# Cross attention: the last key's value and output rows made once per batch, added in the output product per group

### Which function is being tuned?

```python
x = x + cross_attention(layernorm(x), ctx, ctx, W_Q, W_K, W_V, W_O)
x = x + self_attention(layernorm(x), ...)
x = x + mixture_of_experts(layernorm(x), ...)   # top 1 of 32 experts
# cross attention: x (128, 32, 256), ctx (128, 257, 256), 16 heads of 64, all fp32
q = einsum('bsm,hmk->bhsk', Q, W_Q)
k = einsum('bsm,hmk->bhsk', K, W_K)
v = einsum('bsm,hmv->bhsv', V, W_V)
attn = softmax(einsum('bhqk,bhsk->bhqs', q, k) / 8)
out = concat(einsum('bhqs,bhsv->bhqv', attn, v)) @ W_O
```

### What does the change do?

The preamble turns the last context row of all 128 batches, multiplies it with W_V (`v_last_t`) and each head's part of that with W_O (`w_last`), and stores the result, a table of 16 heads x 128 batches x 256, in DRAM (`wl_d`). A group loads its 128 rows of the table (`wlg`). In the batch loop only the column of the last key's probabilities is copied into `px`. Once per group `px` is turned and spread under a mask into `xp`, 128 rows (head, batch) by 256 tokens, and one fp32 product per half of the tokens adds `xp` times `wlg` to the output product, which now holds both halves in one PSUM bank. The split of W_Q and W_O in the preamble moves from VectorE to GpSimd, and W_Q is scaled in an operation of its own. The diff, without declarations and semaphores:

```diff
@@ -62,16 +62,18 @@
         mean_var = sb("mean_var", [P, KC, 2])
         rstd = sb("rstd", [P, KC, 1])
         cx = sb("c_last", [P, D])
-        cxs = sb("cxs", [P, 2, D], F32R)
-        turn = [ctx.enter_context(nc.psum_tensor(f"turn{i}", [P, 512], F32)) for i in range(3)]
-        wk_ps, x_ps = turn[0:2], turn[2]
+        cxt = sb("c_last_t", [P, KC, NB])
+        vlt = sb("v_last_t", [P, NP, NB])
+        wl = sb("w_last", [P, NP, KC, D])
+        turn = [ctx.enter_context(nc.psum_tensor(f"turn{i}", [P, 512], F32)) for i in range(8)]
+        wk_ps, x_ps, vl_ps, wl_ps = turn[0:2], turn[2], turn[3:5], turn[5:8] + turn[2:3]
 
         const_in, cx_in, x_ld = sem("const_in"), sem("cx_in"), sem("x_ld")
         w_in = [sem(f"w_in{i}") for i in range(4)]
-        cx_out = sem("cx_out")
-        w_hi = sem("w_hi")
+        cxt_full, cxt_ok, vl_full, vl_ok, wl_full, wl_act, wl_dve, wl_out, x_free = (
+            sem(n) for n in ("cxt_full", "cxt_ok", "vl_full", "vl_ok", "wl_full", "wl_act", "wl_dve", "wl_out", "x_free"))
+        wq_scaled, wq_hi, wo_hi = sem("wq_scaled1"), sem("wq_hi"), sem("wo_hi")
         wk_turned, wk_hi, wk_lo = sem("wk_turned"), sem("wk_hi"), sem("wk_lo")
-        cx_hi, cx_lo = sem("cx_hi"), sem("cx_lo")
         half_set, aggregated = sem("half_set"), sem("aggregated")
         moments, rstd_done = sem("moments"), sem("rstd_done")
         xn_done, x_turned, xnt_hi = sem("xn_done"), sem("x_turned"), sem("xnt_hi")
@@ -87,11 +89,11 @@
             sp.dma_start(wv[:, :], ins["wv"]).then_inc(w_in[2], 16)
             sp.dma_start(stage[:, 2, :].rearrange("p (j n) -> p j n", n=D),
                          ins["wo"].rearrange("(j p) n -> p j n", p=P)).then_inc(w_in[3], 16)
-            for half_no in range(2):
-                sp.wait_ge(cx_hi if half_no == 0 else cx_lo, 1)
-                sp.dma_start(scratch["cx"][half_no], fp(cxs[:, half_no, :])).then_inc(cx_out, 16)
-            sp.wait_ge(cx_out, 32)
-            sp.wait_ge(w_in[2], 16)
+            wl_rows = scratch["wl"].rearrange("(k s j) b d -> s j b k d", k=KC, s=2)
+            for n in range(NP):
+                sp.wait_ge((wl_act, wl_dve)[n % 2], n // 2 + 1)
+                sp.dma_start(wl_rows[n % 2, n // 2], wl[:, n]).then_inc(wl_out, 16)
+            sp.wait_ge(wl_out, 16 * NP)
 
         @block.gpsimd
         def _(pool):
@@ -100,28 +102,36 @@
             pool.wait_ge(moments, 1)
 
             pool.tensor_tensor(rstd[:, :, :], mean_var[:, :, 1:2], half[:, :, :], ALU.pow).then_inc(rstd_done, 1)
+            pool.wait_ge(wq_hi, 1)
+            pool.tensor_tensor(wq[:, 1, :], stage[:, 0, :], fp(wq[:, 0, :]), ALU.subtract)
+            pool.wait_ge(wo_hi, 1)
+            pool.tensor_tensor(wo[:, 1, :], stage[:, 2, :], fp(wo[:, 0, :]), ALU.subtract)
 
         @block.scalar
         def _(act):
             nc.scalar.dma_start(cx[:, :], ins["ctx"][:, LM, :]).then_inc(cx_in, 16)
             nc.scalar.dma_start(x_in[:, :, :], x_rows[0]).then_inc(x_ld, 16)
-            act.wait_ge(cx_in, 16)
-            nc.scalar.activation(cxs[:, 0, :], cx[:, :], ACT.Copy).then_inc(cx_hi, 1)
+            act.wait_ge(cxt_full, 1)
+            nc.scalar.activation(cxt[:, :, :].rearrange("p c b -> p (c b)"), x_ps[:, 0:KC * NB], ACT.Copy).then_inc(cxt_ok, 1)
             for p in range(NP):
                 act.wait_ge(wk_turned, p + 1)
                 nc.scalar.activation(wkt[:, 0, p, :], wk_ps[p % 2][:, 0:D], ACT.Copy).then_inc(wk_hi, 1)
-            act.wait_ge(w_in[0], 16)
-            nc.scalar.activation(wq[:, 0, :], stage[:, 0, :], ACT.Copy, scale=DK ** -0.5).then_inc(w_hi, 1)
+                if p == 1:
+                    act.wait_ge(w_in[0], 16)
+                    nc.scalar.activation(stage[:, 0, :], stage[:, 0, :], ACT.Copy, scale=DK ** -0.5).then_inc(wq_scaled, 1)
+                    act.wait_ge(wq_scaled, 1)
+                    nc.scalar.activation(wq[:, 0, :], stage[:, 0, :], ACT.Copy).then_inc(wq_hi, 1)
+                if p == 5:
+                    act.wait_ge(w_in[3], 16)
+                    nc.scalar.activation(wo[:, 0, :], stage[:, 2, :], ACT.Copy).then_inc(wo_hi, 1)
             act.wait_ge(x_turned, 1)
             nc.scalar.activation(xnt[:, 0], x_ps[:, :], ACT.Copy).then_inc(xnt_hi, 1)
-            act.wait_ge(w_in[3], 16)
-            nc.scalar.activation(wo[:, 0, :], stage[:, 2, :], ACT.Copy).then_inc(w_hi, 1)
+            for n in range(0, NP, 2):
+                act.wait_ge(wl_full, n + 1)
+                nc.scalar.activation(wl[:, n].rearrange("p k d -> p (k d)"), wl_ps[n % 4][:, :], ACT.Copy).then_inc(wl_act, 1)
 
         @block.vector
         def _(dve):
-            dve.wait_ge(cx_hi, 1)
-            dve.tensor_tensor(cxs[:, 1, :], cx[:, :], fp(cxs[:, 0, :]), ALU.subtract).then_inc(cx_lo, 1)
-
             dve.wait_ge(x_ld, 16)
             for c in range(KC):
                 dve.bn_stats(stats[:, c, :], x_in[:, c, :])
@@ -138,20 +148,40 @@
             for p in range(NP):
                 dve.wait_ge(wk_hi, p + 1)
                 dve.tensor_tensor(wkt[:, 1, p, :], wk_ps[p % 2][:, 0:D], fp(wkt[:, 0, p, :]), ALU.subtract).then_inc(wk_lo, 1)
-            for n, (w, i, k) in enumerate(((wq, 0, DK ** -0.5), (wo, 2, 1.0))):
-                dve.wait_ge(w_hi, n + 1)
-                dve.scalar_tensor_tensor(out=w[:, 1, :], in0=stage[:, i, :], scalar=k, in1=fp(w[:, 0, :]),
-                                         op0=ALU.mult, op1=ALU.subtract)
-                if n == 0:
-                    dve.wait_ge(xnt_hi, 1)
-                    dve.tensor_tensor(xnt[:, 1].rearrange("p c t -> p (c t)"), x_ps[:, :],
-                                      fp(xnt[:, 0]).rearrange("p c t -> p (c t)"), ALU.subtract)
+                if p in (3, 5):
+                    i = (p - 3) // 2
+                    dve.wait_ge(vl_full, i + 1)
+                    dve.tensor_copy(vlt[:, 4 * i:4 * i + 4, :].rearrange("p n b -> p (n b)"), vl_ps[i][:, :]).then_inc(vl_ok, 1)
+            dve.wait_ge(xnt_hi, 1)
+            dve.tensor_tensor(xnt[:, 1].rearrange("p c t -> p (c t)"), x_ps[:, :],
+                              fp(xnt[:, 0]).rearrange("p c t -> p (c t)"), ALU.subtract).then_inc(x_free, 1)
+            for n in range(1, NP, 2):
+                dve.wait_ge(wl_full, n + 1)
+                dve.tensor_copy(wl[:, n].rearrange("p k d -> p (k d)"), wl_ps[n % 4][:, :]).then_inc(wl_dve, 1)
 
         @block.tensor
         def _(pe):
+            def last_values(i):
+                pe.wait_ge(w_in[2], 16)
+                pe.wait_ge(cxt_ok, 1)
+                for n in range(4):
+                    at = (4 * i + n) * P
+                    for c in range(KC):
+                        mm = pe.matmul(vl_ps[i][:, n * NB:(n + 1) * NB], wv[:, c * H * DK + at:c * H * DK + at + P], cxt[:, c, :],
+                                       start=c == 0, stop=c == KC - 1)
+                mm.then_inc(vl_full, 1)
+
             pe.wait_ge(const_in, 16)
+            pe.wait_ge(cx_in, 16)
+            for c in range(KC):
+                mm = pe.transpose(x_ps[:, c * NB:(c + 1) * NB], cx[:, c * P:(c + 1) * P], ident[:, :])
+            mm.then_inc(cxt_full, 1)
             pe.wait_ge(w_in[1], 16)
             for p in range(NP):
+                if p == 4:
+                    last_values(0)
+                if p == 6:
+                    last_values(1)
                 if p >= 2:
                     pe.wait_ge(wk_lo, p - 1)
                 for c in range(KC):
@@ -162,6 +192,20 @@
                 for t in range(KC):
                     mm = pe.transpose(x_ps[:, c * GT + t * P:c * GT + (t + 1) * P], x_in[:, t, c * P:(c + 1) * P], ident[:, :])
             mm.then_inc(x_turned, 1)
+            pe.wait_ge(w_in[3], 16)
+            for j in range(NP // 2):
+                pe.wait_ge(vl_ok, j // 2 + 1)
+                if j == 1:
+                    pe.wait_ge(x_free, 1)
+                if j >= 2:
+                    pe.wait_ge(wl_act, j - 1)
+                    pe.wait_ge(wl_dve, j - 1)
+                for k in range(KC):
+                    for s in range(2):
+                        n, r, p = 2 * j + s, slice(s * DK, (s + 1) * DK), 2 * j + k
+                        mm = pe.matmul(wl_ps[n % 4][:, k * D:(k + 1) * D], vlt[r, p, :], stage[r, 2, p * D:(p + 1) * D], start=True, stop=True)
+                        if k == KC - 1:
+                            mm.then_inc(wl_full, 1)
 
 
 def cross_attention(nc, ins, wq, wkt, wv, wo, xnt, half, ident, scratch):
@@ -320,16 +363,10 @@
                             sp.sem_inc(passed_sp, 1)
                         sp.dma_start(xn[:, :, :], x_rows[bass.ds(g if last else g + 1, 1)].rearrange("g p c d -> p (g c) d")).then_inc(xn_in, 16)
 
-                        if first:
-                            sp.wait_ge(pad_set, 2)
-                        else:
-                            sp.wait_ge(*filled(g, ("u", GB - 1, KC - 1), 1))
-                        for t, part in enumerate((0, 0, 1)):
```

(108 more changed lines are left out.)

### What does the profiler show before the change?

How to read it: one execution, slowest core, us unless ns; L and a number is a source line. 1 busy time by engine, 2 the same in 40 slices (tenths; PEclk the granted TensorE clock), 3 DMA queues, 4 the chain that set the end, 5 groups by cost and what they waited for, 6 DMA issues and landing times. The chain is left out here.

```text
span 2233.4 us, 44973 instructions
## 1 busy us (share of the span) xinstructions
PE 1977.2 (89%) x13652; PEld 1709.7 (77%) x13652; DVE 1416.8 (63%) x3323; ACT 1174.1 (53%) x3007; POOL 680.7 (30%) x949
## 2 busy tenths in 40 slices
PE   4999999999999999989999999987799999977980
PEld 4878778788787878778787787876788888866870
DVE  5655656565565655656566565654589999965862
ACT  4655656565565655656566565654344544432320
POOL 0523315142241423315133241422233333420006
PEclk9999999999999999999999999999788999978995
DMA  3212112121121211212111121211300000106754
GB/s 128 68 49 58 52 39 71 44 63 47 49 65 36 75 44 54 57 39 70 46 56 57 39 71 43 64 48 43 124 29 28 28 31 31 33 13 202 253 188 150
DMA packets 108138, 149.98 MB, mean 67 GB/s; under 512 B 10634, under 2 KB 70933, under 8 KB 106888
## 3 DMA queue, kind: packets, MB, share of 16 engines
q1 hardware_dynamic: 100552, 135.24, 20.0%
q0 software_dynamic: 3072, 8.23, 1.2%
q10 hardware_dynamic: 4480, 6.09, 0.8%
HBM read 126.34 MB, written 23.33 MB: 67 GB/s over the span
## 5 line engine op out<-in xcount | busy, mean ns | idle before, releaser
L606 PE MATMUL u_bank<-pt,cs 128*128 128x512 f32 x1536 | 429.0, 401 | 7.2 <-ACT pt L399 5.6
L606 PE MATMUL s_bank<-ct,qu_high 128*128 128x258 f32 x2048 | 372.4, 305 | 34.9 <-DVE qu_low L489 32.4
L504 DVE TENSOR_REDUCE negmax<-s_bank 128x1 f32<-128x257 f32 x512 | 214.5, 421 | 287.1 <-PE s_bank L606 285.0
L606 PEld LDWEIGHTS s_bank<-ct,qu_high 128*128 128x128 f32 x2048 | 293.7, 195 | 70.5 <-DVE qu_low L489 38.8
L423 ACT ACTIVATE prob<-s_bank,negmax 128x257 f32<-128x257 f32 x512 | 244.4, 477 | 175.3 <-DVE negmax L504 170.9
L606 PEld LDWEIGHTS u_bank<-pt,cs 128*128 128x128 f32 x1536 | 278.8, 188 | 68.5 <-ACT ug L459 9.7
L362 POOL TENSOR_TENSOR prob<-prob,rinv 128x1028 f32<-128x1028 f32 x96 | 217.9, 2270 | 194.9 <-DVE rinv L508 194.9
L357 POOL TENSOR_TENSOR cs<-craw,cs 128x512 fp32r<-128x512 f32 x128 | 165.3, 1292 | 329.2 <-ACT cs L417 329.2
L459 ACT ACTIVATE ug<-u_bank 128x512 f32<-128x512 f32 x256 | 153.4, 599 | 186.4 <-PE u_bank L606 173.7
L606 PE MATMUL s_bank<-ct,qu_low 128*128 128x258 f32 x1024 | 210.3, 287 | 0.0
L489 DVE TENSOR_TENSOR pt<-pt_bank,pt 128x512 fp32r<-128x512 f32 x256 | 173.2, 677 | 26.9 <-ACT pt L399 26.9
(11 more groups left out here) (165 smaller groups left out, 3693.0 us busy)
## 6 DMA issues: line engine op xcount, KB each, us to landing
ct_raw<-in_ctx_t SPq DMA_DIRECT2D x128, 258.0 KB, 2.7
craw<-in_ctx SPq DMA_DIRECT2D x128, 256.0 KB, 2.6
w_expert<-in_w_gate SPq DMA_DIRECT2D x32, 256.0 KB, 3.3
w_expert<-in_w_up SPq DMA_DIRECT2D x32, 256.0 KB, 3.7
w_expert<-in_w_down SPq DMA_DIRECT2D x32, 256.0 KB, 3.9
buf_d<-zero SPq DMA_DIRECT2D x5, 1024.0 KB, 8.9
rows<-buf_d SPq DMA_DIRECT2D x32, 160.0 KB, 2.4
y_d<-y ACTq DMA_DIRECT2D x32, 160.0 KB, 3.3
```

Of the source, the lines that this page charges most:

```text
L504: dve.tensor_reduce(negmax[:, b % 2, r:r + 1], bank_of(("s", b, r))[:, 0:LK], AX.X, ALU.max, negate=True).then_inc(s_max, 1)
L606: mm = pe.matmul(out, w, m, start=first and i == 0, stop=last and i == len(terms) - 1)
```

### How fast was the old version?

| | |
|---|---|
| time, median of 3 runs | 2239.1 us (2233.32 to 2241.44) |
| profiled execution | 2235.24 us, span 2233.4 us |
| TensorE matmul (PE) busy | 1977.2 us, 89% |
| TensorE weight load (PEld) busy | 1709.7 us, 77% |
| VectorE (DVE) busy | 1416.8 us, 63% |
| ScalarE (ACT) busy | 1174.1 us, 53% |
| GpSimd (POOL) busy | 680.7 us, 30% |
| mean granted TensorE clock | 0.946 of full speed |

### What did the forecast say?

TensorE was taken to bound the cross-attention batch loop; 77 us saved less 13, 5 and 8 is 51 us, or 2188 us, and closing gaps may give 2 more: 2186 us, range 2162 to 2212 us.

### What happened to the run time?

The kernel now needs 2.8% more time.

The changed kernel takes 2301.67 us (median of 4 runs, 2299.29 to 2303.76) against 2239.71 us for the kernel before in the same runs: a ratio of 1.0282, 95% interval 1.0259 to 1.0304. It is 62 us slower; 2186 us was forecast.

What follows compares the result with a forecast made beforehand.

Steps and rivals of the forecast that it cites:

- TensorE sets the pace: Batch loop of the cross attention: TensorE works through nearly all of a 7.40 us batch.
- two products and a small transpose less save 0.6 us a batch: Each cross-attention batch on TensorE: two 512-column products worth 0.5 us and the last key's small transpose 0.1 us go.
- 77 had been counted: Cross-attention batch loop: 0.6 us saved times 128 batches, 77 us.
- 26 had been counted: Added costs: 13 us in the output product, 5 us at group ends, 8 us in the preamble.
- it should not bind: GpSimd's 2.27 us scaling in each batch ends 0.54 us before the transposes that need it, so does not hold TensorE.
- 32 fp32 products in the output product cost 13 us: Behind the output product: 32 added fp32 products of 256 columns, 0.32 to 0.49 us each, about 13 us.
- the group ends 5 us: At 16 group ends a four-part spread and wider final addition may cost TensorE 0.3 us each: 5 us.
- 18 had been counted: Output product and group ends together: 13 us for the fp32 products and 5 us for the group ends.
- the preamble loses 8 us net: Preamble: two fills go, some 2.5 us; making the 2 MB table adds perhaps 10 to 12 us; about 8 us lost.
- the strongest way to a slower kernel: Scaling chain holds the batch at 7.3 us, saving only 13 us: 2262 us; slower by over 0.5% given 0.03.

### Why was the prediction wrong?

The kernel became 62 us slower because the change moved an operation out of the way that had kept two others in order. In each batch VectorE had spread the last key's probabilities (0.67 us) before it made the reciprocal that releases GpSimd's scaling of the probabilities. With the spread gone the reciprocal comes earlier. Behind it VectorE splits the next batch's context: it subtracts from it a high part, which ScalarE makes. Before, the reciprocal started as that part was done (924.43 and 924.45 us), and the split started 0.15 us ahead of the scaling. Now the reciprocal starts 0.49 us before the part is done (963.62 and 964.11 us), VectorE has to wait for it, and the scaling starts 0.27 us ahead of the split. The split, which reads two operands from SBUF, then stands still until the scaling is through: 2.18 us instead of 0.66. TensorE's next scores need the split, so it waits 1.2 us where it had not waited, 113.8 us in all, and a steady batch takes 8.16 us instead of 7.40.

This is shown from both sides. The kernel before, with nothing changed but the reciprocal put ahead of one other VectorE operation, took 2299.76 us, 2.8% more, with the split at 2.00 us; of the 0.77 us that its batch grew, 0.53 lie in the stretch where TensorE waits for the split, and 0.24 come from the other operation, which the exchange made later. The changed kernel with a useless 0.67 us operation put back where the spread had been took 2213.18 us, 88 us less than without it, with the split at 0.66 us. With the split, its high part included, moved to a time when GpSimd does not scale, the changed kernel took 2190.75 us, 111 us less.

The Trainium skill, SBUF — State Buffer, section "Who interferes with whom", states this rule: a VectorE instruction with two SBUF inputs and a GpSimd instruction that reads SBUF contend, and whichever is issued second blocks until the first is done. The traces here agree, in both orders: 0.66 us became 2.18 for VectorE as the second, 1.90 became 2.27 for GpSimd as the second.

Point by point:

- Predicted: TensorE sets the pace, and two products and a small transpose less save 0.6 us a batch. Right in the mechanism, while nothing else holds the batch: with the split moved out of the scaling's way a steady batch took 6.88 us instead of 7.40, 0.52 us saved. The sum that gave 2186 us fits that kernel, which took 2190.75 us, and there it is so close partly by luck: six batches of a group took 42.96 us instead of 46.11 and the last 5.27 instead of 5.95, 61 us in 16 groups where 77 had been counted, while the additions cost some 12 us (3.5 in the preamble and 0.51 at each group's end) where 26 had been counted.
- Predicted: the reciprocal that releases GpSimd's scaling comes earlier, and the scaling ends 0.54 us before the transposes that need it, so it should not bind. This is the step that failed. It asked only who waits for the scaling, and not what the scaling does to the engine beside it when it starts earlier: the split took 2.18 us, and TensorE waited 1.23 us a batch for it. A sign stood in the trace before, once in each group: two VectorE operations on the next group's input that began 0.43 us into a scaling took 2.31 us together, until 0.47 us after its end, and the same two take 0.73 us in the changed kernel, where they begin after it. So VectorE operations from SBUF that began inside the scaling had been held all along (though not every kind, see the last section), and in VectorE's order the split of the context came right behind the reciprocal that starts the scaling.

The kernel before, at the fifth batch of a group:

```profile
939.48 2.27 POOL L362 TENSOR_TENSOR prob<-prob,rinv 128x1028 f32<-128x1028 f32 x1 [1.39 <-DVE rinv L508]
939.91 2.31 DVE L572 TENSOR_SCALAR x_next<-x_next,next_mean_var,next_rstd 128x256 f32<-128x256 f32 x2
```

- Predicted: 32 fp32 products in the output product cost 13 us, the group ends 5 us. Too high. From the start of the output product to the next product with W_K a group took 7.44 us instead of 6.65 (922.15 to 929.59 us, against 978.98 to 985.63), 0.8 us, or 13 us for 16 groups, where 18 had been counted. The last batch of a group gained 0.7 us and the way from there to the next stage 0.4 us, so that the group ends cost nothing in the sum.
- Predicted: the preamble loses 8 us net. It lost 3.5 us: the first product of the main part starts at 31.61 us instead of 28.16. The table was ready sooner than estimated; its eight tiles were copied and stored while they were made (the first store is issued at 23.01 us, the last copy ends at 26.68). Another 4 us went behind it in the profiled run: from the first product of the main part to the first transposes of probabilities it took 31.0 us instead of 27.1. Between 32 and 42 us the granted clock was 0.50, the lower level of 1.2 GHz, where the kernel before had 1.00; in the run with the split moved ahead, where it was 1.00 from 37 us on, the same stretch took 28.0 us.
- Predicted, as the strongest way to a slower kernel: the scaling chain holds the batch at 7.3 us. It named the right neighbour for the wrong reason. With the split exchanged with the reciprocal in the changed kernel that chain did hold the transposes, at 7.26 us a batch, and the kernel took 2219.29 us: less than before, not more.

The sum after the fact, by the profiled runs: six batches of a group took 50.05 us instead of 46.11 (951.36 to 1001.41 us against 912.44 to 958.55), 3.94 us, times 16 is 63 us; the preamble and the slow clock after it add 7 us, and the other parts of the groups take about 3 us off. The cross attention ended 67.1 us later (the self attention's first normalisation at 1631.4 us instead of 1564.3). The two profiled runs are 66.5 us apart, the medians 62.

### What carries over to other kernels?

An operation taken off an engine that is not the bottleneck moves everything behind it on that engine, and what those operations release then starts earlier on other engines: look at what will run side by side that did not before, VectorE operations with two SBUF inputs and GpSimd operations above all. Look also at when the inputs of the operations that moved are ready: the split kept its place behind the reciprocal in the program and still started later than the scaling, because it waited for ScalarE. A blocked operation is shown as busy, not as waiting, so look for durations of one shape that differ between two places or two kernels (0.66 and 2.18 us, 1.90 and 2.27 us); the busy share of VectorE rose from 63% to 65% here though it had less to do. Put such a pair at different times by the order of the program, and not by the accident of a third operation's length.

### What did the runs show of the hardware?

- Where the split and the scaling overlapped, the one that started first kept its usual time (0.66 us, 1.90 us), and the other ended about its own length after the first's end (the split 0.55 us, the scaling 1.76 us). So the overlap took at most 0.11 us off the split and 0.14 us off the scaling.
- A VectorE operation with one input in PSUM ran beside the same scaling without loss to either: 0.69 us for the low part of the probabilities, which started 0.16 us ahead of a scaling of 1.90 us, in the kernel before with the reciprocal put ahead of it. A maximum over a PSUM tile that began 0.98 us into a scaling, in the changed kernel with the split put ahead of the reciprocal, took 0.43 us, and 0.42 us outside of one.
- Of the VectorE operations with a single tensor from SBUF, some were held and some were not. At the fourth batch of a group of the kernel before, the statistics of two 128 x 256 tiles began 0.43 us into a scaling and took 0.74 us, and their aggregation took 0.25 us, both as long as outside of a scaling. Adding a constant to 128 x 2 numbers began behind them and took 0.76 us, until 0.02 us after the scaling's end, where it takes 0.17 us outside of one (975.52 us in the changed kernel). The two normalisations shown above were held too. In the changed kernel with the split put ahead of the reciprocal, the same addition of a constant was held for longer, 1.01 us (the last line).

```profile
932.07 2.27 POOL L362 TENSOR_TENSOR prob<-prob,rinv 128x1028 f32<-128x1028 f32 x1 [2.03 <-DVE rinv L508]
932.50 0.74 DVE L562 BATCH_NORM_STATS2 next_stats<-x_next 128x6 f32<-128x256 f32 x2
...
933.32 0.25 DVE L565 BATCH_NORM_AGGREGATE next_mean_var<-next_stats 128x2 f32<-128x6 f32 x2
...
933.60 0.76 DVE L568 TENSOR_SCALAR next_mean_var<-next_mean_var 128x2 f32<-128x2 f32 x1
```

```profile
925.00 1.01 DVE L603 TENSOR_SCALAR next_mean_var<-next_mean_var 128x2 f32<-128x2 f32 x1
```

- The granted clock behind the preamble differed between runs of like programs: from 32 to 42 us it was 0.50 in the changed kernel, and 0.82 and then 1.00 (from 37 us) in the one with the split moved ahead, though TensorE's first products there followed a wait of the same 5.7 us. What decides it stays open; no run tried it.
